# VectorE joins the first image's statistics four ticks later, and the turn's sums five, with two buffers of statistics

### Which function is being tuned?

```python
# x: (128, 128, 56, 56)
x = x + conv(_ln_c(x), conv_W)          # normalize over channels, fold, 3-tap convolution, shifts
t = _to_tokens(x)                       # (128 images, 3136 tokens, 128 channels)
t = t + ffn(_ln_t(t), W, V, gamma, beta)

def ffn(x, W, V, gamma, beta):
    Wx = jnp.einsum('bti,hi->bth', x, W)
    flat = Wx.reshape(B * T, H)
    mean = jnp.mean(flat, axis=0)       # statistics over all 128 images
    var = jnp.var(flat, axis=0)
    Wx = ((flat - mean) * jax.lax.rsqrt(var + BN_EPS) * gamma + beta).reshape(B, T, H)
    # then a recurrence over the tokens: yt = sigmoid(wx_t + yt @ V.T)
```

### What was edited?

A turn's 14 statistics go to one of two buffers in turn. The join of a turn is no longer made on the turn's last tick but with step 3 of the next turn (JOIN_AT), which is four ticks later, and the sums of a turn with step 4 instead of step 1 of that next turn. The first step of a turn now waits for the join of the turn before the last one. The join of the last turn is issued after the ticks, just ahead of its sums. A later scratch area takes the buffer that the last turn doesn't use.

```diff
--- before.py
+++ after.py
@@ -59,6 +59,7 @@
 OWN_ROW = 16
 AGG = 2
 TURNS = PAIRS // AGG
+JOIN_AT = 3
 
 FILL = 8
 PIECED = 2
@@ -190,7 +191,7 @@
         xs = carve(XSLOTS * 2 * TOK).rearrange("p (s i t) -> p s i t", s=XSLOTS, i=2)
         uh = carve(USLOTS * 2 * TN // 2).bitcast(F16).rearrange("p (k i t) -> p k i t", k=USLOTS, i=2)
         ul = carve(USLOTS * 2 * TN // 2).bitcast(F16).rearrange("p (k i t) -> p k i t", k=USLOTS, i=2)
-        zstat = carve(AGG * TPI * 6).rearrange("p (n k) -> p n k", k=6)
+        zstat = carve(2 * AGG * TPI * 6).rearrange("p (b n k) -> p b n k", b=2, k=6)
         zpart = carve(2 * 2 * AGG * TPI).rearrange("p (b k n) -> p b k n", b=2, k=2)
         zturn = carve(2 * TURNS).rearrange("p (k n) -> p k n", k=2)
         zfirst = carve(2 * TURNS).rearrange("p (n k) -> p n k", k=2)
@@ -815,19 +816,17 @@
                 ins.then_inc(s_u, 1)
 
             def batch_stats(t):
-                at = t.n % (AGG * TPI)
+                turn, at = t.n // (AGG * TPI), t.n % (AGG * TPI)
 
                 if at == 0:
-                    at_least(dve, s_agg, t.n // (AGG * TPI))
+                    at_least(dve, s_agg, turn - 1)
                 dve.wait_ge(s_z, 2 * t.n + 1)
-                dve.bn_stats(zstat[:, at, :], zbank[0][:, 0:TN]).then_inc(s_bn, 1)
-
-            def join_first(t):
-
-                if t.n % (AGG * TPI) == AGG * TPI - 1:
-                    turn = t.n // (AGG * TPI)
-                    dve.wait_ge(s_bn, t.n + 1)
-                    dve.bn_aggr(zfirst[:, turn, :], zstat[:, :, :].rearrange("p n k -> p (n k)")).then_inc(s_agg, 1)
+                dve.bn_stats(zstat[:, turn % 2, at, :], zbank[0][:, 0:TN]).then_inc(s_bn, 1)
+
+            def join_first(turn):
+
+                dve.wait_ge(s_bn, (turn + 1) * AGG * TPI)
+                dve.bn_aggr(zfirst[:, turn, :], zstat[:, turn % 2].rearrange("p n k -> p (n k)")).then_inc(s_agg, 1)
 
             def join_sums(turn):
 
@@ -854,8 +853,9 @@
                     low_part(tn)
                 if tz.live:
                     batch_stats(tz)
-                    join_first(tz)
-                    if tz.n % (AGG * TPI) == 1 and tz.n > 1:
+                    if tz.n % (AGG * TPI) == JOIN_AT and tz.n > JOIN_AT:
+                        join_first(tz.n // (AGG * TPI) - 1)
+                    if tz.n % (AGG * TPI) == JOIN_AT + 1 and tz.n > JOIN_AT + 1:
                         join_sums(tz.n // (AGG * TPI) - 1)
                 norm_step(j, 3)
                 if tc.live:
@@ -901,10 +901,11 @@
             def v(i):
                 return vec[:, i:i + 1]
 
+            join_first(TURNS - 1)
             join_sums(TURNS - 1)
             dve.wait_ge(s_agg, TURNS)
             dve.wait_ge(s_turn, TURNS)
-            squared = zstat[:, 0:6, :].rearrange("p n k -> p (n k)")[:, 0:TURNS]
+            squared = zstat[:, TURNS % 2, 0:6, :].rearrange("p n k -> p (n k)")[:, 0:TURNS]
             step(dve.tensor_reduce(zsum[:, :], zturn[:, :, :], mybir.AxisListType.X, ALU.add))
             step(dve.tensor_scalar(zsum[:, :], zsum[:, :], 1.0 / (B * TOK), None, ALU.mult))
             dve.sem_inc(s_bnok, 1)
```

### What did one profiled run look like?

One profiled execution on the slowest core, in us unless ns is written; L12 is line 12 of the kernel. 1 busy time (PEld: TensorE's weight loads), 2 busy tenths in 40 slices (PEclk: granted clock), 3 DMA queues, 4 the chain that ended last, 5 costly groups with the idle time before them and its releaser, 6 DMA issues. The chain is left out here.

```text
span 2555.3 us, 50148 instructions; the slowest of 8 cores (2547.8 to 2555.3 us)
## 1 busy us (share of the span) xinstructions
PE 2438.2 (95%) x17838; PEld 1001.9 (39%) x17838; DVE 2175.9 (85%) x3535; ACT 2079.8 (81%) x3800; POOL 2128.4 (83%) x1217
## 2 busy tenths in 40 slices
PE   4899999999999999999999999999999999799996
PEld 1333333333333333333333333333333333366664
DVE  4788888888888888898888888888888888789995
ACT  3788888888888888888888888888888887577774
POOL 5798999899989998999989998999899986454444
PEclk8999999999999999999999999999999999899998
DMA  8978778887878877878897788777888872635522
GB/s 204 244 179 228 197 200 197 227 210 201 200 204 210 199 197 194 224 192 202 202 248 196 194 197 230 194 198 199 219 201 202 202 217 81 199 104 203 203 102 102
DMA packets 82093, 498.57 MB, mean 195 GB/s; under 512 B 9848, under 2 KB 18092, under 8 KB 67756
## 3 DMA queue, kind: packets, MB, share of 16 engines
q1 hardware_dynamic: 81844, 495.31, 74.0%
HBM read 437.27 MB, written 51.69 MB: 191 GB/s over the span
## 5 line engine op out<-in xcount | busy, mean ns | idle before, releaser
L389 POOL TENSOR_TENSOR arena<-arena 128x896 f32<-128x896 f32 x440 | 920.3, 2091 | 165.5 <-ACT arena L642 165.1
L572 POOL TENSOR_TENSOR arena<-arena 128x896 f16<-128x896 f32 x448 | 854.6, 1908 | 23.1 <-ACT arena L654 18.2
L1006 PE MATMUL banks<-arena,cw_all 64*128 64x448 f16 x7056 | 750.2, 354 | 1.0 <-DVE arena L802 0.7
L802 DVE TENSOR_TENSOR arena<-arena,banks 128x896 f32<-128x896 f32 x448 | 482.5, 1077 | 177.5 <-PE banks L1006 176.1
L1021 PE MATMUL banks<-arena,wc_h 128*128 128x448 f16 x1792 | 486.3, 353 | 10.7 <-ACT banks L662 5.8
L813 DVE SCALAR_TENSOR_TENSOR arena<-arena,banks 128x896 f32<-128x896 f32 x448 | 482.9, 1078 | 8.7 <-PE banks L994 8.3
L1006 PEld LDWEIGHTS banks<-arena,cw_all 64*128 64x128 f16 x7056 | 312.3, 94 | 408.0 <-issue 145.8
L1038 PE MATMUL banks<-arena,sel_pair 128*32 128x448 f32 x896 | 425.6, 557 | 36.2 <-DVE arena L389 18.5
L618 ACT CAST arena<-banks 128x448 f16<-128x448 f32 x448 | 235.0, 525 | 266.2 <-DVE banks L789 264.8
L642 ACT ACTIVATE arena<-arena 128x896 f32<-128x896 f32 x448 | 420.7, 940 | 25.7 <-DMA arena<-r 22.0
L624 ACT ACTIVATE arena<-arena 128x896 f32<-128x896 f32 x448 | 427.2, 953 | 2.5 <-DVE arena L802 2.5
(11 more groups left out here) (140 smaller groups left out, 2916.9 us busy)
## 6 DMA issues: line engine op xcount, KB each, us to landing
arena<-x SPq DMA_DIRECT2D x64, 1792.0 KB, 10.9
arena<-r SPq DMA_DIRECT2D x124, 784.0 KB, 18.6
arena<-x SPq DMA_DIRECT2D x64, 1344.0 KB, 16.3
arena<-r SPq DMA_DIRECT2D x132, 448.0 KB, 13.0
arena<-r SPq DMA_DIRECT2D x124, 336.0 KB, 16.3
x_dram<-arena SPq DMA_DIRECT2D x8, 3136.0 KB, 22.2
arena<-x_dram SPq DMA_DIRECT2D x4, 6272.0 KB, 23.8
out_x<-arena SPq DMA_DIRECT2D x4, 6272.0 KB, 19.9
```

Source lines behind the costliest of these rows:

```text
L389: eng.tensor_tensor(low, low, two_steps(k + TN, up_at(t)), ALU.add).then_inc(s_fold, 1)
L572: pool.tensor_tensor(ul[:, t.n % USLOTS], xs[:, t.pair % XSLOTS, :, TN * t.g:TN * (t.g + 1)], uh[:, t.n % USLOTS], ALU.subtract).then_inc( ...
L802: dve.tensor_tensor(v, v, cbank[:, :, 0:TN], ALU.add).then_inc(s_x1, 1)
L1006: return pe.matmul(cbank[:, i, 0:TN], w[half, tap, :], rows, start=first, stop=last)
```

### How long did it take before?

| | before |
|---|---|
| device time, median of 3 runs | 2555.72 us (2555.32 to 2594.39) |
| the profiled execution's own time | 2557.1 us |
| its span on the slowest core | 2555.3 us (cores 2547.8 to 2555.3) |
| granted TensorE clock, mean of each core | 0.986 to 0.991 |
| busy: TensorE | 2438.2 us, 95% |
| busy: VectorE | 2175.9 us, 85% |
| busy: ScalarE | 2079.8 us, 81% |
| busy: GpSimd | 2128.4 us, 83% |
| joins of the statistics, L830 | 32 x 534 ns |
| sums of a turn, L836 | 32 x 154 ns |

### Did it help?

New time over old: 0.9927, so faster.

The kernel after takes 2536.84 us (median of 20 runs) against 2555.52 us before: 18.7 us less. The ratio is 0.9927, with a 95% interval of 0.9904 to 0.9950, which is 13 to 25 us. In some runs of every kernel the cores of one or both dies worked at a lower granted clock and took longer; the ratios leave those runs out, the medians don't. The profiled executions took 2534.4 us after and 2557.1 us before, 22.7 us apart, somewhat more than the medians.

A forecast was written before the change was run, and what follows sets the result against it. The prediction took TensorE to set the pace in the first pass, so that only its waits could be won back. From a gain of 17 to 27 us it took 22 us, for 2534 us, range 2524 to 2554 us.

The forecast's parts named there:

- TensorE's wait for VectorE's low part: Rstd spread at L985 waiting for VectorE's L795 in the first pass: the wait that stands out, 24.7 us in 30 waits.
- The join delays the clamp past the start of GpSimd's low part (L572): At L783, after the 0.53 us aggregate: the clamp starts 0.41 us behind GpSimd and takes 1.75 us, otherwise 0.44 us.
- At least 0.53 us for each of 32 turns: Lower figure of the gain: the aggregate's 0.53 us leaves the loaded tick in each of 32 turns, 17 us.
- at most all of the 24.7 us: Upper figure of the gain: if the clamp starts before L572, the whole wait at L985 goes, 24.7 us x 32 / 29 = 27 us.
- 22 us: Gain taken for the forecast, between 17 and 27 us, because another engine's wait may take some of it.
- The aggregate in its new tick costs nothing: Four ticks later, before the addition at L802, VectorE otherwise idles about as long as the aggregate's 0.53 us.
- The way to the other side: Earlier clamp still finds GpSimd busy, old wait stays, aggregate delays L802 by 0.2 us per turn: 2562 us; slower by over 2%: 0.01.

### Why was the prediction right, and where its terms were off?

The prediction was 2534 us with a range of 2524 to 2554, and 2536.84 us was measured, a ratio of 0.9927 (0.9904 to 0.9950). The main cause of the gain: the join of the statistics, 0.53 us on VectorE, stood in a tick in which VectorE had no idle time. It made the two following ticks of TensorE, which sets the pace, 0.90 us longer in 21 turns, 18.9 us in all (medians of the distances between TensorE's rstd spreads). With the join put four ticks later they are as short as in the rounds without a join. Three runs show that it is the place. With the join three ticks later still, again in a tick with the two operations on the variance, the time was 2554.61 us, all of the gain lost. With the joins inside the ticks left out the time was 2536.87 us, as after. With the sums of a turn put back at their old step it was 2536.34 us, so no part of the gain is seen in them.

Point by point (the clamp is VectorE's L783, which raises the variance to at least 0; it is called held where it takes 1.7 us or more while GpSimd runs):

- *TensorE's wait for VectorE's low part is what can be won back.* Right: 24.7 us in 30 waits between 300 and 2200 us before, 9.5 us in 8 waits after. But these 15 us are not the whole gain of 18.7.
- *The join delays the clamp past the start of GpSimd's low part (L572), and it then takes 1.75 us instead of 0.44.* Right as to what happens: the median of the clamp went from 1734 to 440 ns without a change to it. But it isn't the whole price. In one more pair of kernels the clamp had a form that also writes out a sum and took 0.60 us while GpSimd ran. There the join at its old place still cost 11.5 us more than at its new one. The prediction saw one way from VectorE to TensorE. There are two: a late normalization also makes ScalarE late, and its square of the second image's z then holds up TensorE's second projection, by 0.52 us in that kernel. The two overlap in time, so before the change almost only the longer wait is seen at its place, 0.69 us.
- *At least 0.53 us for each of 32 turns, 17 us; at most all of the 24.7 us, scaled from the 29 joins of that stretch to 32, 27 us.* The sum held, its terms didn't, and that 22 us came so near is in part luck, as two errors offset each other. The saving is 0.90 us and not 0.53, and it comes in 21 turns and not in 32. In 8 turns TensorE convolves a pair of the core's own images in those ticks, which take 5.28 us either way, and the last 3 turns stand at the end of the pass, where the ticks are no longer than after. The upper figure took all 30 waits for the join's. Of those, 10 stand in rounds without a join. 7 of 1.26 us belong to the rounds that make the deviations of an own pair (8 in the whole first pass), where an extra subtraction of 0.83 us makes the clamp late. They are still there after, 8.8 of the 9.5 us. They went away, for about 10 us, only with the clamp in the other form. And 3 of 0.67 us belong to rounds in which the clamp started 0.11 to 0.13 us ahead of GpSimd's low part and took 2.25 us or more all the same.
- *The aggregate in its new tick costs nothing, as VectorE idles there.* Right: VectorE idled 0.83 us there before (median), the addition behind the join still waits 0.40 us for TensorE, and without the joins nothing more is gained.
- *The way to the other side, that the earlier clamp still finds GpSimd busy.* It mostly didn't come about: the clamp starts 0.11 us ahead of GpSimd's low part. That is a thin margin and no guarantee, as one clamp after started ahead and still took 2.27 us, for a wait of 0.68 us. 21 of the 66 clamps are still long; 8 of them are the own rounds', and 7 more start 0.11 to 0.15 us behind GpSimd in ticks in which TensorE convolves an own pair and doesn't wait.

### What carries over to other kernels?

- A small instruction is priced by the tick it stands in, not by its length: 0.53 us of VectorE cost 0.90 us of TensorE in a loaded tick and nothing that could be measured four ticks later. Look for the tick in which an engine has no idle time and the engine that sets the pace waits for it, and clear that one.
- When a wait is removed and the time doesn't move, look for a second path from the same late engine. Here the wait for VectorE hid one for ScalarE. The clamp issued ahead of the normalization swapped 0.69 us of the one for 0.57 us of the other and 0.2 us in the tick before, and the kernel took 2557.31 us, no less than before.
- Count in which rounds a wait stands before scaling its total: 10 of the 30 had another cause.
- Busy time can hide a wait: the held clamp shows up as 1.7 us of work. One instruction of one shape with 435, 1734 and 2265 ns as shortest, median and longest is the sign.

### What did the runs show of the hardware?

VectorE's clamp, a tensor_scalar with input and output in the SBUF, took 0.44 us in most rounds in which it started about 0.1 us ahead of GpSimd's low part, a tensor_tensor, which then took 2.08 us instead of about 1.90. When it started 0.08 to 0.56 us behind it (slowest core, before and after, steady stretch) it took 1.7 to 2.1 us and ended 0.25 us after GpSimd's instruction did. The Trainium skill, page "SBUF — State Buffer", section "Who interferes with whom", says that the two engines share a pair of ports and that whoever issues first has it for the whole instruction while the other waits. It says there that tensor_scalar can take the pair in its two-port modes, but not in the form that also writes out its accumulator. The traces agree in most rounds: 0.2 us of start time decide over 1.3 us or more. They don't in all, as 34 of 168 clamps before and 14 of 335 after, over the 8 cores, started about 0.1 us ahead and took 2.24 us or more, with GpSimd's instruction at its short 1.9 us. In all these rounds an earlier GpSimd instruction was still running when the clamp started. By the measurement, then, the earlier start of the two does not always win; what decides stays open.

The form with the accumulator took 0.60 us, and 0.07 us for writing out the sum, under a running GpSimd instruction: 0.23 us more than the best case and over 1 us less than the held ones. An fp32 tensor_tensor of VectorE with both inputs in the SBUF (32 x 448) took 2.29 us instead of 0.83 when it started 0.08 us behind GpSimd's low part.
